# The loads of C issued by ScalarE through its own queue, in a decoder layer with a state-space scan

**Profiler page.** One profiled execution on the slowest core, in us unless ns is written; L12 is line 12 of the kernel. 1 busy time (PEld: TensorE's weight loads), 2 busy tenths in 40 slices (PEclk: granted clock), 3 DMA queues, 4 the chain that ended last, 5 costly groups with the idle time before them and its releaser, 6 DMA issues.

```text
span 1521.7 us, 24707 instructions
## 1 busy us (share of the span) xinstructions
PE 1087.4 (71%) x5712; PEld 650.5 (43%) x5713; DVE 924.3 (61%) x1589; ACT 628.6 (41%) x1131; POOL 686.6 (45%) x561
## 2 busy tenths in 40 slices
PE   3676778877877777786787777874642069999990
PEld 1232444544544444543543444542532046666650
DVE  5995475476576577556657567557676623333436
ACT  4564444444444444443544444452445712222210
POOL 0004675676676676565677566570002811111110
PEclk9686988898898998898999988897765579999995
DMA  9805998889999979999979999995324422222218
GB/s 343 280 3 105 186 162 181 184 160 198 186 177 167 184 171 183 186 174 164 186 175 184 184 177 156 190 142 207 144 101 149 159 91 84 86 85 84 83 55 338
DMA packets 139640, 245.56 MB, mean 161 GB/s; under 512 B 15536, under 2 KB 40624, under 8 KB 139616
## 3 DMA queue, kind: packets, MB, share of 16 engines
q1 hardware_dynamic: 131632, 222.46, 68.9%
q0 software_dynamic: 5680, 18.65, 3.3%
q10 hardware_dynamic: 2304, 4.20, 0.7%
HBM read 203.49 MB, written 41.75 MB: 161 GB/s over the span
## 4 chain that ended last, share of the span: by engine, by line
DMA 28%; PE 23%; SPq 22%; issue 12%; DVE 9%; ACT 3%; POOL 1%; DVEq 0%; ACTq 0%; POOLq 0%
DMA q_parts<-parts 10%; SPq L403 9%; SPq L400 8%; DMA Cs<-bc_rows 6%; DMA k_parts<-parts_b 6%; PE bank L1231 5%; PE bank L1213 5%; PE bank L1214 5%; DMA Bs<-bc_rows 4%; SPq L426 4%; DMA o_r<-pair_y 1%; PE bank L1201 1%; PE bank L951 1%; DVE h L1387 1%; PE bank L1157 1%
## 5 line engine op out<-in xcount | busy, mean ns | idle before, releaser
L568 POOL TENSOR_TENSOR hC<-h,Cs 128x512 f32<-128x512 f32 x256 | 329.4, 1287 | 234.0 <-DMA Cs<-bc_rows 126.9
L761 ACT ACTIVATE bank<-delta,negA 128x512 f32 (+1 forms) x256 | 176.9, 691 | 461.5 <-DVE h L1387 459.8
L1013 PE MATMUL bank<-hC,identF 128*128 128x512 f32 x512 | 315.2, 701 | 39.9 <-ACT uy L749 35.8
L1387 DVE TENSOR_TENSOR_SCAN h<-bank,dBu 128x512 f32<-128x512 f32 x256 | 307.3, 1211 | 1.1 <-POOL dBu L561 1.1
L1369 DVE TENSOR_TENSOR dBu<-bank,Bs 128x512 f32<-128x512 f32 x128 | 87.9, 687 | 256.0 <-DMA Bs<-bc_rows 232.7
L561 POOL TENSOR_TENSOR dBu<-du,Bs 128x512 f32<-128x512 f32 x128 | 162.4, 1269 | 78.8 <-DMA Bs<-bc_rows 66.0
L1056 PEld LDWEIGHTS bank<-vf,pT 128*128 128x128 f32 x1280 | 190.1, 212 | 11.6 <-issue 9.7
L1056 PE MATMUL bank<-vf,pT 128*128 128x33 f32 x1280 | 184.2, 281 | 0.0
L1406 DVE TENSOR_REDUCE mx<-bank 128x1 f32<-128x128 f32 (+3 forms) x256 | 113.4, 481 | 49.1 <-PE bank L1030 48.6
L1213 PE MATMUL bank<-wg,e_xT 128*128 x468 | 141.5, 315 | 0.0
L1214 PE MATMUL bank<-wu,e_xT 128*128 x468 | 141.4, 315 | 0.0
(11 more groups left out here) (226 smaller groups left out, 1759.1 us busy)
## 6 DMA issues: line engine op xcount, KB each, us to landing
Bs<-bc_rows SPq DMA_DIRECT2D x256, 256.0 KB, 10.4
Cs<-bc_rows SPq DMA_DIRECT2D x256, 256.0 KB, 10.6
slots_x<-zeros SPq DMA_DIRECT2D x1, 10023.0 KB, 38.4
e_x<-slots_x SPq DMA_DIRECT2D x39, 257.0 KB, 3.3
q_st<-q_parts SPq DMA_DIRECT2D x64, 128.0 KB, 6.5
k_st<-k_parts SPq DMA_DIRECT2D x64, 128.0 KB, 5.1
o_r<-pair_y SPq DMA_DIRECT2D x16, 512.0 KB, 10.0
wg<-in_wg_t SPq DMA_DIRECT2D x8, 704.0 KB, 9.8
```

The source lines that it names most:

```text
L568: nc.gpsimd.tensor_tensor(hC[:, n % NHC], h[:, n % NH], Cs[n % NCC][:], ALU.mult).then_inc(hC_done, 1)
L761: nc.scalar.activation(ps_dA[(n + 2) % NDA][:], delta[:, nx % 2], ACT.Exp, scale=negA[:, nx % NG, (n + 2) % NST:(n + 2) % NST + 1]).then_i ...
L1013: mm(ps_y[:], identF[:], hC[:, n % NHC], start=n == 0, stop=n == NST - 1, skip_group_check=True).then_inc(y_acc, 1)
L1387: v.tensor_tensor_scan(h[:, n % NH], ps_dA[n % NDA][:], dBu[:, n % NDB], 0.0, ALU.mult, ALU.add).then_inc(scan_done, 1)
```

**Old kernel.**

| what | value |
|---|---|
| time, median of 3 runs | 1522.05 us (1515.4 to 1522.69) |
| the profiled execution's own time | 1523.52 us |
| its span | 1521.7 us |
| busy: PE (matmul), DVE, POOL, ACT | 71%, 61%, 45%, 41% |
| DMA over the span | 161 GB/s; queue 1 holds the 16 engines 68.9% of the span |
| loads of B, of C | 256 each, 256 KB, 10.4 and 10.6 us from issue to landing |
| chain of waits, largest shares | DMA 28%, PE 23%, SyncE's queue 22% |
| in it, issues of C (L403) and of B (L400) | 9% and 8% |
| idle of DVE before dBu (L1369), most of it for B | 256.0 us, 232.7 us |
| idle of POOL before hC (L568), most of it for C | 234.0 us, 126.9 us |
| idle of ACT before dA (L761), most of it for the scan | 461.5 us, 459.8 us |

**Reference program.**

```python
Bm = x_dbl[:, DR:DR + DS]
Cm = x_dbl[:, DR + DS:]
delta = jax.nn.softplus(jnp.einsum('er,brl->bel', dt_proj_w, dt_lo) + dt_proj_b[None, :, None])
A = -jnp.exp(A_log)

def step(state, xs):
    d_t, B_t, C_t, u_t = xs
    dA = jnp.exp(d_t[..., None] * A)
    state = state * dA + (d_t * u_t)[..., None] * B_t[:, None, :]
    y_t = jnp.einsum('ben,bn->be', state, C_t)
    return (state, y_t)
```

**Modification.** ScalarE issues the loads of C from step 0 on, in each step before it waits for the scan and makes dA; the first two of the run are still SyncE's. ScalarE runs on into a turn that isn't there by two loads, for which SyncE waits after its last turn.

```diff
@@ SyncE, load_turn
                     if not (last and n + NBB >= NST):
                         wait_dBu(sp, it, n)
                         load_B((n + NBB) % NST, (it + (n + NBB) // NST) // NG)
-                    if not (last and n + C_AHEAD >= NST):
-                        sp.wait_ge(hC_done, it * NST + n + C_AHEAD + 1)
-                        load_C((n + C_AHEAD) % NST, (it + (n + C_AHEAD) // NST) // NG)
-
                     if last:
                         continue
@@ SyncE, after the last turn
             load_turn(TURNS - 1, True)
+            for k in range(C_AHEAD):
+                sp.wait_ge(d_C[k], (TURNS * (NST // NCC) + 1) * 16)
@@ ScalarE, before its first turn
             take_xd(NB - 1)
+            act.wait_ge(d_rows[0], 16)
+            act.wait_ge(d_rows[1], 16 * (NB - 1))
             act.wait_ge(d_zero, 16)
@@ ScalarE, turn
                     if n == NST - 2:
 
                         act.wait_ge(dt_done, it + 2)
+                    k = n + C_AHEAD
+                    act.wait_ge(hC_done, it * NST + k + 1)
+                    apart(act, act_steps)
+                    act.dma_start(Cs[k % NCC][:], bc_rows[NST + k % NST:NST + k % NST + 1, bass.ds((it + k // NST) % TURNS // NG * S, S)]
+                                  .broadcast_to([P, S])).then_inc(d_C[k % NCC], 16)
                     act.wait_ge(scan_done, it * NST + n + 2 - NDA + 1 + NDB)
```

**Effect.** Change in run time: +0.5%.

The changed kernel took 1533.13 us (median of 20 runs, 1527.36 to 1538.49) against 1525.11 us of the kernel before in the same comparison (20 runs, 1515.4 to 1533.29). The ratio is 1.005, with a 95% interval of 1.0033 to 1.0068: slower by half a per cent, where 1458 us had been forecast. The changed kernel as it is was not timed on them again.

A forecast was written before the change was run, and what follows sets the result against it. The prediction took SyncE's issuing of row loads to pace the turns, with transfers as the remaining floor. Gaining about half of 8.7 us, 4 us in each of 16 turns, takes 64 us off 1522: 1458 us, range 1400 to 1525.

The forecast's parts named there:

- SyncE's queue sets the pace: In the sixteen turns, SyncE issues 32 row loads a turn back to back; B and C take some 3 of 3.4 us a step.
- the transfers had room: At 772 us, 169 GB/s in a share of 0.80 was read as 211 GB/s at full share, against 177 over the loop.
- The floor for the transfers: Per turn, 9.7 MB at 211 GB/s take 46.0 us, 8.7 us below the turn; about half was expected gained.
- the sum: Turns of 54.7 us, about 4 us saved in each: 16 x 4 = 64 us off 1522.
- B and C are held up by the round trips of q and k: SyncE's queue stops for q_parts (10.74 us) and k_parts (6.99 us), and B and C wait behind; C would no longer.
- The cost on ScalarE: ScalarE's 16 issues of 0.33 us add 5.3 us a turn to 24.8 us busy, fitting in its idle time.
- The strongest way to the other side: Both queues share the slow issue; ScalarE pays 24 us a turn, losing perhaps 2: 1555 us; slower by over 0.5%, chance 0.14.
- the division that misled the prediction: At 772 us, the rate of 169 GB/s over its share of 0.80, taken as 211 GB/s at full share.

**Why the prediction was wrong.**

The main cause of the outcome: each turn moves about 9.9 MB, 8.4 MB of them the rows of B and C, and at the place where the tensor that they are loaded from (bc_rows) lies in DRAM the 16 transfer engines moved them at 175 to 177 GB/s, with one issuer and with two. That is 56 us a turn, before and after. The change moved issues and no bytes, so the kernel took 1533 us against 1525 us. Moving bc_rows by 512 KB and nothing else brought the changed kernel to 0.930 times the kernel before, and the kernel before to 0.928 times itself; in both the turn is then 47.6 us, which is what the engines' own work takes (47.8 us with the loads of B and C cut to a quarter and the waits for q and k removed).

- **That SyncE's queue sets the pace, since its issues take 1.48 us once several are under way, was wrong.** This is the step that failed. The issues did become short, from a median of 1057 ns to 333 ns for B, with 339 ns on ScalarE for C, and the rate stayed (177 and then 175 GB/s). Slow issues came with slow landings: in the kernel before a load landed 10.4 us after its issue and one was issued every 1.75 us, so some six were under way, which its profile already showed. With bc_rows moved by 512 KB and all 32 issues a turn still on SyncE, a load of B landed after 4.2 us, an issue took 333 ns (medians), and the kernel 1391.1 us, beside 1498.2 us with bc_rows at its old place. The queue had never been the limit. The number of loads under way is not enough to make an issue slow: behind 5 to 7 loads that had not landed it took 1.23 us in the kernel before, and 0.33 us with bc_rows moved (medians). What in the queue takes the time is not shown.
- **That the transfers had room, 211 GB/s at full share against 177, was wrong.** The figure came from one stretch of 4 us with 169 GB/s in a share of 0.80, and beside it 139 GB/s in a share of 0.60 was read as room. But the loads issued from 764 to 776 us landed 10.7 to 11.7 us later, so work was waiting all along. Over 14 turns of the kernel before, by the records of the packets, steps 0 to 7 ran at 155 GB/s in a share of 0.94, and steps 8 to 15, where the shorter packets of q and k go between, at 200 GB/s in 0.96; so no single rate at full share holds. The floor for the transfers at this place was not 46 us a turn but the 56.1 us that the turn took (the 54.7 us of the sum came from two turns alone). With C's loads cut to a quarter, waits and issues in place, the changed kernel took 0.927 times the kernel before.
- **That B and C are held up by the round trips of q and k was wrong as a cost.** The chain of waits does pass there, with 10.74 and 6.99 us. With both waits for the landing of q and k removed, and bc_rows at its old place, the changed kernel took 1.002 times the kernel before.
- **The cost on ScalarE was sized rightly** (0.33 us forecast, 0.339 measured), and its effect is small: the complete kernels with bc_rows moved differ by 0.2% (1393.3 and 1391.1 us, ranges that overlap). With the waits for q and k removed as well, the kernel with C on ScalarE was 0.4% slower (1397.2 and 1391.5 us, ranges that don't touch), so a small cost is not ruled out.
- **The strongest way to the other side** named a limit that both queues share. There is one, the transfers themselves, but it lay on the landing and not on the issue, so ScalarE did not pay 1.48 us an issue. Its direction came true, but by 8 us in place of 33 us, and not by the reason that it gave.

The Trainium skill, "DMA: Bandwidth & Descriptors", section "Issuing engines are not separate DMA queues", says that transfers started by different engines run on the same 16 DMA engines and that a second issuer saves only the time of issuing. The runs agree: 177 and 175 GB/s with one issuer and two at the old place, and 207 and 208 GB/s at the new one.

The 0.5% itself (interval 0.3% to 0.7%) is not settled, and it was measured in one comparison only; the changed kernel with bc_rows moved by 64 KB, which left the rate as it was, took 1.002 times the kernel before (0.998 to 1.005). In the traces steps 8 to 15 take 0.8 us a turn more (28.4 to 29.1 us) and steps 0 to 7 0.2 us less. C then lands 3 to 7 us before its use in steps 12 to 15 (medians of 14 turns), while B of steps 13 to 15 lands at the moment of its use; before, both landed less than 1 us before their use there. That C's queue takes a part of the transfers from the more urgent B is what this suggests, but no run gave B a precedence. The granted clock of TensorE in the turns also fell from 0.88 to 0.84; its idle stretches of over 2 us between matmuls came to 109 us in place of 97 us there. With the waits for q and k away and bc_rows at its old place, at a clock of 0.87, the kernel took 1.0021 times the kernel before (0.9999 to 1.0043). No run separates the two.

**What to carry to other kernels.**

When issues on a queue are slow, look at the time from issue to landing before giving the work to a second queue: 10 us of landing with a load every 2 us point to the transfers and not to the issuer, and then a second issuer only moves the waiting (here waits for C fell from 126.9 to 30.1 us, those for B rose from 298.6 to 332.9 us, and GpSimd's for the scan from 55.4 to 118.3 us). Compare the rate over whole turns, not over 4 us, and don't take a share below 1 for room while loads take long to land. And an experiment that adds a DRAM tensor moves those behind it; declare it last, or an address may pass for the effect of a wait.

**What the runs showed of the hardware that was not expected.**

Where a small DRAM tensor lies can decide the rate at which its rows are spread over 128 partitions. The same loads of 2 KB rows, by the same instructions, ran at 176 GB/s in a share of 0.93 at one place, at 180 GB/s and 0.95 64 KB further on, and at 208 GB/s and 0.75 512 KB further on (190 to 880 us). The 180 are no gain: without the waits for q and k the old place gave 181 GB/s too, on a chip where the kernel before took as long. At 512 KB the turn no longer asked for more. The clearest pair is 140 to 150 us of the kernel before, as it is and with bc_rows 512 KB further on, where both keep the transfers at nine tenths:

```profile
140.00:150.00 10.00, 9.16 (x35) 4.41 (x36) 9.90 (x17) 6.21 (x10) 6.30 (x5) 0.80 0.90 144
```

```profile
140.00:150.00 10.00, 9.60 (x35) 4.19 (x34) 9.90 (x16) 6.01 (x11) 8.27 (x8) 0.89 0.91 288
```

Dividing the rate over the turns by its share, 208 / 0.75 = 277 GB/s, gives an estimate of what that place could give, with the same doubt as the division that misled the prediction. By the records, a packet of 2 KB took 177 ns in the kernel before and 110 ns with the place changed (190 to 880 us). Part of such a mean is the load on the transfers: at the old place, with C's loads cut to a quarter, it was 132 ns. The change of place shows in the page of the profile as a different mean time per packet (127 and 90 ns over queue 1) with equal packets and bytes. Why one stretch of DRAM is slower than another is not shown. The placement of pair_y moved along with bc_rows, but nothing touches it in the turns.

The Trainium skill, "DMA: Bandwidth & Descriptors", section "Latency and other measured facts", tells of a similar loss, of copies whose rows lie at large powers of two apart in HBM. Our rows are 8 KB apart and each load repeats one row, so no run here shows that it is the same thing; what agrees is that the layout in DRAM alone changes the rate.
